# Rounding between inverse steps, state decay on ScalarE, spread state queries and fewer filler products in a gated delta-rule layer

**Profile.** How to read it: one execution, slowest core, us unless ns; L and a number is a source line. 1 busy time by engine, 2 the same in 40 slices (tenths; PEclk the granted TensorE clock), 3 DMA queues, 4 the chain that set the end, 5 groups by cost and what they waited for, 6 DMA issues and landing times.

```text
span 1621.3 us, 32688 instructions; the slowest of 8 cores (1607.0 to 1621.3 us)
## 1 busy us (share of the span) xinstructions
PE 1168.9 (72%) x9982; PEld 621.5 (38%) x10096; DVE 975.1 (60%) x2435; ACT 777.6 (48%) x2059; POOL 996.5 (61%) x882
## 2 busy tenths in 40 slices
PE   0568888888989327778777877877777877877852
PEld 0234444444444214334334434434434434434420
DVE  1335767766545024566766766776766766766752
ACT  0146566566565223344554554554554455554432
POOL 6113365464322476656787788787788788787622
PEclk9789999999999755668769778678778779778676
DMA  9936445444352788844765765765866656654000
GB/s 152 175 80 198 133 154 165 137 170 133 120 179 101 178 201 167 176 107 96 172 148 129 161 145 128 160 142 124 172 137 146 146 138 150 149 132 103 27 26 26
DMA packets 184690, 222.32 MB, mean 137 GB/s; under 512 B 86819, under 2 KB 107587, under 8 KB 184522
## 3 DMA queue, kind: packets, MB, share of 16 engines
q1 hardware_dynamic: 176570, 207.61, 51.4%
q0 software_dynamic: 7952, 12.62, 5.1%
HBM read 168.49 MB, written 63.96 MB: 143 GB/s over the span
## 4 chain that ended last, share of the span: by engine, by line
PE 37%; POOL 23%; DVE 14%; issue 13%; ACT 4%; DMA 4%; SPq 2%; another core or an unknown queue 1%; POOLq 0%; DVEq 0%; ACTq 0%
PE bank L739 11%; PE bank L921 6%; POOL pd L665 4%; PE bank L1002 4%; DMA w_v<-Wv 3%; PE bank L911 2%; PE bank L944 2%; POOL ya L687 2%; POOL tx_ L668 2%; POOL tx_ L671 2%; PE bank L900 2%; DVE cx L1649 2%; DVE p_ L1549 2%; PE bank L765 2%; DVE p_ L1559 1%
## 5 line engine op out<-in xcount | busy, mean ns | idle before, releaser
L1549 DVE TENSOR_TENSOR p_<-tx_,bank 128x128 f32<-128x128 f32 x256 | 72.8, 284 | 285.9 <-PE bank L921 189.7
L921 PE MATMUL bank<-bd,utc 64*64 64x64 f32 (+3 forms) x1280 | 164.0, 340 | 78.8 <-ACT utc L1213 58.0
L1237 ACT ACTIVATE bd<-ad,hm 128x96 f32<-128x96 f32 (+1 forms) x512 | 183.7, 419 | 39.9 <-DMA sqk<-qm_ 39.5
L569 POOL TENSOR_TENSOR kd_<-kh_,gneg_ 128x1024 f32<-128x1024 bf16 x16 | 30.4, 1902 | 251.1 <-PE bank L765 194.4
L911 PE MATMUL bank<-idf,u_ 128*64 128x128 f32 x224 | 78.6, 351 | 146.0 <-DVE u_ L1562 95.6
L1213 ACT COPY utc<-bank 64x128 f32<-64x128 f32 x224 | 57.9, 258 | 230.1 <-PE bank L911 230.1
L665 POOL TENSOR_TENSOR pd<-are,tx_ 128x512 f32<-128x512 f32 (+2 forms) x96 | 164.8, 1717 | 0.0
L921 PEld LDWEIGHTS bank<-bd,utc 128*64 128x64 f32 (+1 forms) x1280 | 87.7, 172 | 173.8 <-issue 171.2
L944 PE MATMUL bank<-wo_,idb 128*128 128x512 bf16 x297 | 129.4, 500 | 2.0 <-issue 2.0
L1223 ACT COPY u_<-bank 128x32 f32<-128x32 f32 x224 | 41.8, 187 | 176.2 <-DVE p_ L1559 169.8
L911 PEld LDWEIGHTS bank<-idf,u_ 128*64 128x64 f32 x224 | 27.9, 125 | 216.9 <-issue 214.8
(11 more groups left out here) (196 smaller groups left out, 3090.9 us busy)
## 6 DMA issues: line engine op xcount, KB each, us to landing
are<-sdc SPq DMA_DIRECT2D x64, 1024.0 KB, 13.4
x_<-x SPq DMA_DIRECT2D x16, 512.0 KB, 6.6
sk<-k_ SPq DMA_DIRECT2D x16, 512.0 KB, 6.3
skt<-kt_ SPq DMA_DIRECT2D x16, 512.0 KB, 2.9
sqt<-qt_ SPq DMA_DIRECT2D x16, 512.0 KB, 3.6
sa<-am_ SPq DMA_DIRECT2D x16, 512.0 KB, 3.9
sqk<-qm_ SPq DMA_DIRECT2D x16, 512.0 KB, 5.3
lkt<-skt SPq DMA_DIRECT2D x32, 256.0 KB, 14.8
```

The source lines that it names most:

```text
L921: mm = e.matmul(r[h2 * 64:(h2 + 1) * 64, :, lo * 8:hi * 8], s_utc[0:k1, u0 + h2 * 64:u0 + (h2 + 1) * 64], bd[:, h2, :, (lo - 1) * 8:(hi - ...
L1237: block = e.activation(out=bd[:, :, hp], in_=ad, func=AF.Copy, scale=s_hm[:, hp:hp + 1])
L1549: first = e.tensor_tensor(p1, sq4(t3, 0), row4(r3[:, :, 0:4]), ALU.mult)
```

**Timings so far.**

| what | before |
|---|---|
| time, median of 3 runs (range) | 1626.08 us (1619.51 to 1630.56) |
| profiled execution: time, span | 1622.86 us, 1621.3 us |
| busy PE / DVE / ACT / POOL | 1168.9 / 975.1 / 777.6 / 996.5 us |
| chain that ended last: PE / POOL / DVE / ACT | 37% / 23% / 14% / 4% |
| products of line 944 | 297, 129.4 us busy |
| granted TensorE clock, 1010 to 1042 us (slots 0 to 7 of a pair) | 0.62 |
| granted TensorE clock, 1042 to 1071 us (slots 8 to 15) | 0.89 |
| granted TensorE clock, 588 to 1010 us | 0.74 |

**Task.**

```python
def step(S, inp):
    k_t, q_t, v_t, beta_t, a_t = inp
    S = S * a_t[..., None, None]
    kv_mem = jnp.einsum('bhd,bhde->bhe', k_t, S)
    delta = (v_t - kv_mem) * beta_t
    S = S + k_t[..., :, None] * delta[..., None, :]
    y_t = jnp.einsum('bhd,bhde->bhe', q_t, S)
    return (S, y_t)
...
ctx = _rmsnorm(ys, norm_w) * jax.nn.silu(gate)
return ctx @ Wo.T + bo
...
scales = jnp.maximum(jnp.max(jnp.abs(blocks), axis=-1) / FP6_E2M3_MAX, eps)
q = _nearest_on_grid(blocks / scales[..., None], _GRID)
...
x = x + _layernorm(attn(_layernorm(x)))
x = x + _layernorm(ffn(_layernorm(x)))
```

**Change tried.**

`round_r` of the pair two before is called inside `inverses` of the even window, after its sixth step, instead of ahead of it. The state's decay goes from one VectorE product of 128x512 to eight ScalarE products of 128x64 (`fade`), four ahead of ScalarE's copy of the first half of the turned values and four behind it. The first window's queries to the state are spread 1, 2, 2 head pairs in slot 3 and 3 in slot 4, instead of 2, 2, 4 in slot 3. The products of line 944 go in slots 0 and 9, and one of two goes in slot 8.

```diff
-        def inverses(w):
+        def inverses(w, between=None):
...
             d6 = own(e.tensor_tensor(z[:, :, :, 0:2], z[:, :, :, 0:2], zt, ALU.add))
+            if between is not None:
+                round_r(between)
             e.wait_ge(*d6)
...
-            if 2 <= q <= NPAIR + 1:
-                round_r(q - 2)
+            rounded = q - 2 if 2 <= q <= NPAIR + 1 else None
             if 2 * q + 2 < NW:
-                inverses(2 * q + 2)
+                inverses(2 * q + 2, rounded)
+            elif rounded is not None:
+                round_r(rounded)
...
-                for n in range(2 - c % 2):
+                for n in range({0: 0, 8: 1, 9: 0}[slot] if slot in (0, 8, 9) else 2 - c % 2):
...
                 if slot == 3:
-                    queried(2 * q, *((0, 2), (2, 4), (4, 8))[part])
+                    queried(2 * q, *((0, 1), (1, 3), (3, 5))[part])
+                if slot == 4 and part == 2:
+                    queried(2 * q, 5, 8)
...
+        def fade(w, rnd):
+
+            for hp in range(rnd * 4, rnd * 4 + 4):
+                o = w % 2 * 512 + hp * DH
+                last = e.activation(out=s_sgm[:, hp * DH:(hp + 1) * DH], in_=s_s[:, o:o + DH], func=AF.Copy,
+                                    scale=s_gend[:, w * 8 + hp:w * 8 + hp + 1])
+            last.then_inc(*tick("sg", (w, rnd)))
...
+                    if w + 1 < NW:
+                        e.wait_ge(*(at("snew", (w, 1)) if w else at("zero", "all")))
+                        fade(w, 0)
                     e.wait_ge(*at("ut0", w))
                     e.copy(s_utk[r0:r0 + 64, 0:512], P_UT[0:64, :]).then_inc(*tick("utk0", w))
+                    if w + 1 < NW:
+                        fade(w, 1)
...
-                if c == 7 and w + 1 < NW:
-                    gs = s_gend[:, w * 8:(w + 1) * 8].unsqueeze(2).broadcast_to((128, NP, DH))
-                    s3 = s_s[:, b * 512:(b + 1) * 512].rearrange("p (h e) -> p h e", h=NP)
-                    if w == 0:
-                        e.wait_ge(*at("zero", "all"))
-                    e.tensor_tensor(s_sgm[:].rearrange("p (h e) -> p h e", h=NP), s3, gs, ALU.mult
-                                    ).then_inc(*tick("sg", w))
...
-                        e.wait_ge(*at("sg", w))
                         for rnd, bank in ((0, P_UT), (1, P_SU)):
                             o = (1 - b) * 512 + rnd * 256
+                            e.wait_ge(*at("sg", (w, rnd)))
                             e.wait_ge(*at("su", (w, rnd)))
```

**Predicted.** It took VectorE's solve, waiting for GpSimd's inverses at each pair of windows, as the bound. Wait 46, decay 13 and fillers 13 us sum to 72, counted as about 62 for late rounding: 1564 us, range 1535 to 1602.

**Outcome.** New time over old: 0.9674, so faster.

The changed kernel took 1573.26 us in the median of four runs (1570.51 to 1640.68) against 1628.32 us (1619.51 to 1659.33) for the kernel before: a ratio of 0.9674, 95% interval 0.9617 to 0.9730. The upper ends of both ranges are executions in which the cores of one die ran at a lower granted clock; the ratio leaves them out. The profiled execution took 1572.13 us, its slowest core 1570.4 us.

What follows compares the result with a forecast made beforehand.

Steps and rivals of the forecast that it cites:

- The mechanism it put first: GpSimd stands idle after the residual add; starting the inverse there, rounding inside it, ends the inverse some 5.9 us earlier.
- The wait for GpSimd, 46 us: VectorE's idle time before a chunk that ended on GpSimd: 3.6 us a pair won by the solve, 46 us.
- The fillers, 13 us: Two products took 0.97 us of the chain in chunk 0; one each in chunks 8 and 9 mostly given back: 13 us.
- The rival feared here: TensorE's granted clock falls to 0.62 in both halves of a pair as fillers go: 1650 us; chance of slower 0.06.
- The decay, 13 us, counted once a pair: Moving decay off VectorE, ahead of its copy, frees about 0.9 us a window; counted one per pair, 13 us.
- The spread queries, "free little": Spreading the first window's queries to the state was said to free little; no size given.
- The give-back at slot 10, 10 us: Rounding after step six ends near 1050.0 and may hold back VectorE's masked multiply: sum 72 us counted as about 62.

**Why the prediction was right, and where it was not.**

The main cause of the 53.5 us that were saved between the first chunk and the last is the move of the rounding into the inverse. With this move alone the kernel before took 1579.1 us against 1629.9, a ratio of 0.9691, where the whole change reached 0.9674; by the traces that is 46.0 of the 53.5 us. It is not the only way to a large part of the gain: with the other three moves alone the kernel took 1592.3 us, which is 33.1 us saved by the traces, and the two gains overlap. The forecast was 1564 us in a range of 1535 to 1602, measured 1573.3. The mechanism it put first was right. That the sum came so near is in part luck: the wait was priced some 11 us too high, the fillers 13 too high and the give-back some 4 too low, and a gain at the window's start that was not foreseen, with the queries' share, made up for most of it. The terms one by one (slots 0 to 15 are the chunks of a pair of windows):

**The wait for GpSimd, 46 us.** The forecast said that GpSimd, idle between its residual add and the constants for rounding, could start the inverse at once, and that VectorE would win its whole wait of 46.3 us. The wait did vanish, from 47.5 us in the mean over the cores. But the interval from an odd window's last chunk to the next chunk 0 shrank from 8.47 to 5.76 us, 2.7 us a pair and not 3.6, and 35.5 us over all pairs, because VectorE then waits for TensorE's last products at the window's start: that wait before chunk 0 rose from 2.8 to 14.8 us. The term was too large by a quarter.

**The full clock at the window's start, not foreseen.** The step that failed was to price the wait by VectorE's idle time alone. While VectorE waited for GpSimd, TensorE stood idle for 3.44 us in the mean before its first transpose of chunk 0, and the granted clock of slots 0 and 1 was 0.64 and 0.53 of full speed. With the gap at 0.79 us it was 1.00 and 0.87. Eight products that nobody reads, put into that gap of the kernel before, kept the wait (51.0 us) and yet brought the time from 1631.0 to 1607.2 us, with 1.42 us a pair less in slots 0 to 4. So the wait's removal paid twice. Of the 1.42 us, 1.09 lie in slots 0 to 2, where the clock was 0.98, 0.80 and 0.72. In slot 3 the clock hardly moved (0.52 to 0.56); there one product of VectorE, which comes at another time beside GpSimd when the slots ahead of it are shorter, fell from 2.28 to 1.71 us. The clock's fall was put off and not prevented: in slot 3 it stood at 0.50 to 0.57 in every kernel measured. The Trainium skill says in TensorE: Matmul & The Clock Gate, section What's actually happening, that "the default state is throttled, and activity releases the throttle"; the trace agrees, with the clock at 1.00 ahead of the idle gap and at 0.52 in the three slots behind it.

**The fillers, 13 us.** The forecast charged the 0.97 us that two filler products took in chunk 0 to the fillers. That price was the half clock's: behind eight products in the gap, the same two took 0.61 us, and slot 1 fell from 3.96 to 3.10 us with both in place. With the rounding moved and all fillers in place, slot 1 took 3.11 us, against 3.06 in the changed kernel. With the rounding left as before but the other moves made, fillers out included, slot 1 took 3.17 us. Either remedy mends slot 1; the two do not add. Putting all fillers back into the changed kernel gave 1569.6 us, so their removal gained nothing; slot 2 then took 2.80 us in place of 3.24, at a clock of 0.89 in place of 0.54. The rival feared here, that the clock of both halves would fall to 0.62 as the fillers go, did not come: over pairs 5 to 15 slots 0 to 7 went from 0.63 to 0.70 and slots 8 to 15 from 0.93 to 0.89. The second half's fall goes with the rounding's move and not with the fillers: it stood at 0.89 with the rounding moved alone, at 0.88 with all fillers put back, and at 0.98 with the fillers out and the rounding left as before.

**The decay, 13 us, counted once a pair.** With the decay put back on VectorE the kernel took 1585.7 us, 12.4 more than the changed one. The size held, but not for the reason given. The forecast expected 0.9 us from each window and let the rounding swallow the even window's share. It was slot 7, the even window's last chunk, that grew (by 0.53 us), and slot 15 by only 0.03; the rest of the 0.92 us a pair is spread over other slots, and its cause stays open. The forecast had read one product of 2.44 us, in slot 7, and taken it for both windows: in slot 15 of the kernel before the product took 0.68 us in the median. In slot 7 the decay ran beside GpSimd's residual add. The Trainium skill's GPSIMD Engine Reference, section Specifications, says that GpSimd shares its SBUF interfaces with VectorE and contends with instructions of two SBUF inputs; the trace agrees for this one, as the same product took 2.28 to 2.50 us beside the residual add and 0.68 with GpSimd idle.

**The spread queries, "free little".** The forecast gave them no term in its sum. With the queries back in slot 3 alone the kernel took 1583.8 us, about 10 more than the changed one, and 0.78 us a pair more by the trace, nearly as much as the decay. The forecast had not looked at slots 3 and 4 (3.69 and 3.97 us before), where TensorE runs at half clock (0.52 and 0.51) and the eight products behind the last part, 1.12 us in the kernel before, stand ahead of the next chunk's transpose. These prices are of moves put back one at a time: decay, queries and fillers all put back together cost 5.9 us.

**The give-back at slot 10, 10 us.** The forecast said that rounding after step six would end late for VectorE's multiply. Slot 10 grew by 1.09 us a pair, 14.3 us over all pairs, and by 0.83 with the rounding moved alone. The wait in front of the multiply grew from 0.19 to 1.33 us in the mean over the cores and pairs 5 to 15. Whether an earlier step would take it back was not tried.

By the traces, the move of the rounding alone is 2.68 us a pair from the wait, 1.24 from slots 0 to 2 at a higher clock and 0.57 from slot 3 at the same clock, less 0.28 lost in slot 4 and 0.83 given back at slot 10: with the other slots 3.33 of the change's 4.10 us. The other three moves together added 0.77 on top, though without it they gained 2.58; the overlap lies mostly in slots 0 to 4, which gained 1.54 us without it and 1.74 us in the whole change. That slot 3's gain is that of VectorE's shorter product is read from the traces and was not tested by itself.

**What to carry to other kernels.**

A wait on one engine is also idle time of the others, and a TensorE that idles can pay again, at half clock, after the wait has ended: look at the granted clock behind a wait before pricing what its removal is worth. A product's duration on the chain belongs to the clock it was read at, so a price read at half clock is not what its removal brings once the clock is restored. A gain behind a mended wait is not the clock's throughout: look slot by slot, as one came here at an unchanged clock, from a VectorE product that met another step of GpSimd. Moves that mend the same loss do not add; running the main one alone, and all the others without it, shows the overlap (3.33 and 2.58 us a pair alone, 4.10 together).

**What the runs showed of the hardware.**

Added work made the kernel faster: eight products of 512 columns, 1.90 us in all, placed where TensorE stood idle, took 23.8 us off the median (1631.0 to 1607.2). They cut the mean idle gap before chunk 0 from 3.44 to 1.62 us, and the clock of slot 0 rose from 0.64 to 0.98 of full speed.

How long a product of VectorE with two inputs in SBUF took depended on what GpSimd ran beside it. In the kernel before, the state's decay took 0.68 us with GpSimd idle, 0.68 in the median beside steps of the inverse (slot 15) and 2.28 to 2.50 beside the residual add. The multiply by the scales (line 1614 before, 1633 after) took 1.21 to 1.23 us with GpSimd idle and 1.78 to 1.80 beside the inverse's first step alone; after the change it met later steps of the inverse and took 1.60 us. VectorE's copy out of PSUM took 0.68 us with GpSimd idle and busy alike (1038.91 us before, 1218.54 us after), so not every operation of VectorE pays for GpSimd's.
